# A state-space scan kernel: the two halves of its output product, run per chunk instead of per half sequence

## What was changed

The two steps "within" and "across" become one step "y" for each of the four chunks. A y step first does the four across products of its chunk, which now start the accumulation, then the four within products of the same chunk. The four y steps stand at places 0.25, 0.3, 0.6 and 0.8 of a step, where within stood at 0.25 and across at 0.6. Between the first and the second comes an xd step (four transposes), between the second and the third come a gate step, a scan, an xd, cb and var. The waits follow: the first y now also waits for cp, and each y for the state of the chunk before its own. The places that waited for within or across now wait for the last y of that step. TensorE's cb moves from -0.74 to -0.55, that is from between the first xd and the last scan of a step to behind the second xd. The matmuls are the same in number and shape.

```diff
--- before.py
+++ after.py
@@ -1573,7 +1573,7 @@
 
     AT = {
         "pe": {"raw": (-2.5, -2), "scan": (-1.1, -1, -0.8, -0.6), "xd": (-0.75, -0.6), "cp": (-0.2,),
-             "cb": (-0.74,), "st": (0.05,), "within": (0.25,), "across": (0.6,), "gate": (0.15, 0.3), "var": (1.45,),
+             "cb": (-0.55,), "st": (0.05,), "y": (0.25, 0.3, 0.6, 0.8), "gate": (0.15, 0.3), "var": (1.45,),
              "out": (1.85, 2.2)},
         "act": {"raw": (-2.45, -2), "silu": (-1.4, -1.2), "cb": (-0.5,), "gate": (0.15, 0.35),
              "square": (1.05, 1.1), "mean": (1.45,), "out": (1.95, 2.2)},
@@ -1673,7 +1673,7 @@
     def reader(st):
 
         c = st % 7 + 1
-        return st // 7 * 2 + c // 4
+        return st // 7 * 2 + c // 4, c % 4
 
     def wait_read(self, w):
 
@@ -1768,7 +1768,11 @@
                         t = e.matmul(S[32 * h:32 * h + 32, i, :], m.Bd[:, i, h, :],
                                      m.XD[:, 4 * c4 + i, h * 64:h * 64 + 64], start=True, stop=True)
                 t.then_inc(P.sem, 1)
-            elif kind == "within":
+            elif kind == "y":
+                i = step[2]
+                c = 4 * c4 + i
+                o = slice(c * 128, c * 128 + 128)
+                v = slice(i * 128, i * 128 + 128)
                 w.wait_ge(self.results, self.dn["cb", n])
                 w.wait_ge(self.pooled, self.gn["cb", n])
                 w.wait_ge(self.results, self.dn["xd", n, 0])
@@ -1776,30 +1780,19 @@
                 if n > 0:
                     w.wait_ge(self.results, self.dn["end", n - 1, 0])
                     w.wait_ge(self.results, self.dn["end", n - 1, 1])
-                for i in range(4):
-                    c = 4 * c4 + i
-                    v = slice(i * 128, i * 128 + 128)
-                    for h in range(4):
-                        r = slice(64 * (h % 2), 64 * (h % 2) + 64)
-                        t = e.matmul(net.PS[r, self.Y[h // 2], v], m.XD[:, c, h * 64:h * 64 + 64], m.LT[:, h, c, :],
-                                     start=(i == 0), stop=True, skip_group_check=True)
-                t.then_inc(P.sem, 1)
-            elif kind == "across":
-                w.wait_ge(self.results, self.dn["cp", n])
-                w.wait_ge(self.results, self.dn["h", n, 2])
-                for i in range(4):
-                    c = 4 * c4 + i
-                    if c == 0:
-                        continue
-                    o = slice(c * 128, c * 128 + 128)
-                    v = slice(i * 128, i * 128 + 128)
+                if c > 0:
+                    w.wait_ge(self.results, self.dn["cp", n])
                     w.wait_ge(self.results, self.dn[("h", n, i - 1) if i else ("h", n - 1, 3)])
                     H = m.H[self.state(n, i - 1) % 4]
                     for h in range(4):
                         q = slice(32 * h, 32 * h + 32)
                         r = slice(64 * (h % 2), 64 * (h % 2) + 64)
-                        t = e.matmul(net.PS[r, self.Y[h // 2], v], H[q, :], m.CP[q, o], start=False, stop=True,
-                                     skip_group_check=True)
+                        e.matmul(net.PS[r, self.Y[h // 2], v], H[q, :], m.CP[q, o], start=True, stop=True,
+                                 skip_group_check=True)
+                for h in range(4):
+                    r = slice(64 * (h % 2), 64 * (h % 2) + 64)
+                    t = e.matmul(net.PS[r, self.Y[h // 2], v], m.XD[:, c, h * 64:h * 64 + 64], m.LT[:, h, c, :],
+                                 start=(c == 0), stop=True, skip_group_check=True)
                 t.then_inc(P.sem, 1)
             elif kind == "var":
                 p = self.take(w, step, self.A)
@@ -1914,14 +1907,14 @@
                 h = step[2]
                 w.wait_ge(self.products, self.pn[step])
                 if n > 1:
-                    w.wait_ge(self.products, self.pn["within", n - 2])
+                    w.wait_ge(self.products, self.pn["y", n - 2, 3])
                 e.tensor_tensor_scan(m.LT[:, h, four, :].rearrange("p a b -> p (a b)"), self.bank(step, self.B),
                                      m.ident4, 0.0, ALU.mult, ALU.add).then_inc(D.sem, 1)
             elif kind == "xd":
                 c = c4 * 4 + 2 * step[2]
                 w.wait_ge(self.products, self.pn[step])
                 if n > 1:
-                    w.wait_ge(self.products, self.pn["within", n - 2])
+                    w.wait_ge(self.products, self.pn["y", n - 2, 3])
                 e.tensor_tensor(m.XD[:, c:c + 2, :].rearrange("p c (h d) -> p c h d", h=4),
                                 self.bank(step, self.B).rearrange("p (c h d) -> p c h d", c=2, h=4),
                                 m.dt[:, b * 8 + c:b * 8 + c + 2, 4 * g:4 * g + 4].unsqueeze(3).broadcast_to(
@@ -1930,7 +1923,7 @@
                 p = self.bank(step, self.B)
                 w.wait_ge(self.products, self.pn[step])
                 if n > 1:
-                    w.wait_ge(self.products, self.pn["across", n - 2])
+                    w.wait_ge(self.products, self.pn["y", n - 2, 3])
                     for i in range(4):
                         if not self.last_chunk(n - 2, i):
                             w.wait_ge(D, self.dn["h", n - 2, i])
@@ -1956,7 +1949,7 @@
                 st = self.state(n, i)
                 w.wait_ge(self.products, self.pn["st", n])
                 if st > 3:
-                    w.wait_ge(self.products, self.pn["across", self.reader(st - 4)])
+                    w.wait_ge(self.products, self.pn["y", *self.reader(st - 4)])
                 new, old = m.H[st % 4], m.H[(st - 1) % 4]
                 if c4 + i == 0:
                     e.tensor_copy(new, S[:, i, :]).then_inc(D.sem, 1)
@@ -1968,7 +1961,7 @@
             elif kind == "end":
                 s = step[2]
                 tile = 2 * g + s
-                w.wait_ge(self.products, self.pn["across", n])
+                w.wait_ge(self.products, self.pn["y", n, 3])
                 if n > 1:
                     w.wait_ge(self.products, self.pn["out", n - 2, 0])
                     w.wait_ge(self.products, self.pn["out", n - 2, 1])
```

## The program it belongs to

```python
xBC = silu(conv(xBC) + conv_b)
x, Bm, Cm = split(xBC)                  # x: B, L, 32, 64;  Bh, Ch: B, L, 32, 32
dt = softplus(dt + dt_bias)
a = exp(dt * -exp(A_log))
db = dt[..., None, None] * x[..., None] * Bh[:, :, :, None, :]
states = associative_scan(combine, (a, db), axis=1)[1]     # s_t = a_t * s_(t-1) + db_t
y = einsum('blhps,blhs->blhp', states, Ch) + D_param[None, None, :, None] * x
y = y.reshape(Bb, Ll, D_SSM) * silu(z)
yg = y.reshape(Bb, Ll, G, D_SSM // G)
y = (yg * rsqrt(mean(yg * yg, -1) + EPS)).reshape(Bb, Ll, D_SSM) * norm_w
return y @ W_out + b_out
```

## Where the time went without the edit

| | |
|---|---|
| median of 3 runs | 2833.8 us (2833.18 to 2836.31) |
| profiled execution, its own time | 2833.8 us |
| its span | 2832.1 us |
| TensorE busy (matmul) | 2672.8 us, 94% |
| TensorE weight load | 1713.3 us, 60% |
| VectorE busy | 1674.1 us, 59% |
| ScalarE busy | 1064.3 us, 38% |
| GpSimd busy | 928.0 us, 33% |
| first and last start of a within matmul | 1888.6 and 2474.9 us from the span's start |

### Its profile

The page is one execution under the profiler, slowest core; times in us unless marked ns, Lnnn a source line. Parts: engine busy times, 40 slices in busy tenths (PEclk is TensorE's granted clock), DMA queues, the critical chain, the costliest instruction groups (busy, mean ns, idle before and its releaser), DMA issues. The chain is left out here.

```text
span 2832.1 us, 35447 instructions
## 1 busy us (share of the span) xinstructions
PE 2672.8 (94%) x13556; PEld 1713.3 (60%) x13556; DVE 1674.1 (59%) x3449; ACT 1064.3 (38%) x1953; POOL 928.0 (33%) x898
## 2 busy tenths in 40 slices
PE   7988989999999999999999998979999999969996
PEld 4445445564556566566566566746666666746995
DVE  6776671216575563755753333578888898743333
ACT  2544552103444543444444112434444444322222
POOL 3221210003232231322321003526676776653004
PEclk8999999999999999999999998889999999969998
DMA  5222211013000000000000200000000000061223
GB/s 186 61 76 52 68 31 60 0 58 89 1 1 1 1 1 1 1 1 1 1 16 3 101 0 30 1 16 16 12 16 15 13 16 13 12 259 66 72 72 103
DMA packets 55961, 108.98 MB, mean 38 GB/s; under 512 B 8128, under 2 KB 32832, under 8 KB 54640
## 3 DMA queue, kind: packets, MB, share of 16 engines
q1 hardware_dynamic: 52720, 98.32, 11.0%
q0 software_dynamic: 3072, 8.39, 0.9%
HBM read 71.10 MB, written 27.00 MB: 35 GB/s over the span
## 5 line engine op out<-in xcount | busy, mean ns | idle before, releaser
L1229 PE MATMUL ps<-back 128*128 128x512 f32 x576 | 292.1, 596 | 0.3 <-ACT back L1270 0.3
L1270 ACT ACTIVATE back<-ps 128x512 f32<-128x512 f32 x288 | 170.0, 597 | 266.3 <-PE ps L1220 264.7
L1265 ACT ACTIVATE back<-ps,front 128x128 f32<-128x128 f32 (+7 forms) x256 | 188.9, 738 | 77.1 <-DVE front L1310 75.0
L1220 PEld LDWEIGHTS ps<-front,back 128*128 128x128 f32 x1152 | 140.9, 141 | 118.1 <-issue 94.7
L1353 POOL TENSOR_TENSOR back<-back 128x512 f32<-128x512 f32 x72 | 91.4, 1270 | 359.5 <-DVE back L1298 359.3
L1363 POOL TENSOR_SCALAR back<-back,front 128x128 f32<-128x128 f32 (+5 forms) x192 | 142.5, 745 | 191.3 <-DVE front L1329 188.6
L1310 DVE TENSOR_REDUCE front<-ps 128x1 f32<-128x128 f32 (+7 forms) x256 | 194.0, 758 | 8.8
L809 ACT ACTIVATE back<-ps 128x1024 f32<-128x1024 f32 (+1 forms) x192 | 150.9, 810 | 127.7 <-PE ps L721 127.2
L1918 DVE TENSOR_TENSOR_SCAN back<-ps,back 128x512 f32<-128x512 f32 x128 | 155.8, 1218 | 47.5 <-PE ps L1728 47.2
L1303 DVE TENSOR_TENSOR ps<-ps,front 128x128 f32<-128x128 f32 x256 | 76.1, 297 | 166.0 <-PE ps L1211 166.0
L1220 PE MATMUL ps<-front,back 128*128 128x128 f32 x1152 | 170.5, 273 | 3.4 <-DVE back L1335 3.4
(11 more groups left out here) (305 smaller groups left out, 5753.3 us busy)
## 6 DMA issues: line engine op xcount, KB each, us to landing
whole<-l_w SPq DMA_DIRECT2D x32, 512.0 KB, 14.0
front<-back SPq DMA_DIRECT2D x128, 64.0 KB, 2.0
rounded<-qh SPq DMA_DIRECT2D x28, 256.0 KB
rounded<-kh SPq DMA_DIRECT2D x56, 128.0 KB
xg<-front SPq DMA_DIRECT2D x1, 6016.0 KB, 31.6
front<-xg SPq DMA_DIRECT2D x47, 128.0 KB, 2.2
yg<-front SPq DMA_DIRECT2D x47, 128.0 KB, 1.7
front<-l_win SPq DMA_DIRECT2D x1, 4640.0 KB, 17.7
```

The lines of the kernel that those rows point to most:

```text
L1220: t = e.transpose(p[:, h * 128:h * 128 + 128], self.P[n % 2][:, h, j * 128:j * 128 + 128], net.ident)
L1229: e.matmul(PS[:, 7, :], self.V[:, j, G % 4 * 128:G % 4 * 128 + 128], self.turned(("turn", n, j)), start=(j == 0), stop=(j == qt)).then_inc ...
L1265: e.activation(self.P[n % 2][:, h, :nk], s[:, :nk], ACT.Exp, bias=st[:, 0, h:h + 1], scale=1.0, accum_out=st[:, 1, h:h + 1]).then_inc(A.se ...
L1270: e.activation(self.turned(step), self.bank(step), ACT.Copy).then_inc(A.sem, 1)
```

## Measured

Slower: a run takes 1.2% more time than it did.

| | before | after |
|---|---|---|
| first timing: median, lowest to highest (us) | 2833.49, 2829.98 to 2836.31 | 2868.55, 2855.11 to 2872.73 |
| second timing (us) | 2836.03, 2827.91 to 2839.71 | 2873.04, 2868.04 to 2873.84 |
| ratio, 95% interval, first timing | | 1.0118, 1.0094 to 1.0143 |
| ratio, 95% interval, second timing | | 1.0132, 1.0110 to 1.0155 |

What follows compares the result with a forecast made beforehand. The prediction took TensorE to bound the scan stage: 2834 us plus 23 us for further entries into within and across runs, less a little for weight loads under the running product, gave 2854 us; range 2832 to 2880 us.

Steps and rivals of the forecast that it cites:

- The bound: Scan stage: TensorE sets the pace, busy 99.94 of 100 us; VectorE, busy 86.18, has slack for a half-microsecond later end.
- The size: Within and across runs on TensorE: three more entries of each, at 0.10 and 0.14 us; 0.72 us a step, 23 us.
- The discount: TensorE weight loads: a little off the sum where the next weights load under the running product; 2854 us results.
- cb: TensorE's cb moved: alters only the order in which three PSUM banks come free, counted as nothing.
- The rival that was named: Scan stage: if stalls hide behind across products and shared banks, evener order and later cb return 12 us; faster 0.14.

## Afterwards

### Why the prediction was right, and where its terms were too small

**What the change costs.** The change cuts the 16 within products (128 rows by 64 columns of the array) and the 16 across products (32 by 64) of a step into four alternating runs each. TensorE sets the pace in this stage, 99.9 to 100 of 100 us busy before and after, so whatever it adds to its own program is added to the time. The main cause of the slower kernel is the changes of shape on TensorE: each costs about 0.15 us, and a step has 10.5 of them at these runs where it had 4. At each, the first weight load of the new shape begins together with its first product, instead of under the product ahead, and the load path is idle until then, for 0.17 us behind products of 128 columns. The Trainium skill, "TensorEngine Tiling (Array Packing)", section Key Properties, states that a change of tiling mode drains TensorE. The trace is in line with it: no load of a new shape starts under a product of the old one, and a change costs 0.15 to 0.18 us.

**What shows it.** With a step's products in two pieces instead of four (across of two chunks, then within of the same two) the kernel took 1.0019 times the time of before; with the split undone and only the move of cb left, 0.9975 times. With only the within products cut in four and the across products whole, so that no chunk's within run follows its across run, it took 1.0139 times, as much as the change (1.0118 and 1.0132); it has 9 changes of shape a step, and lost more to the clock than the change did. With the within products of another chunk behind each across run it took 1.0080 times, less than the change, but its scan stage, at full clock (half of the time at half clock taken off), was as long as with the change, 657.6 us: neither the chunk nor the addresses matter. Over the kernel with only cb moved, the stage at full clock grew by 11 us with 2 further changes a step, by 25.5 with 5 and by 32 with 6.5, which is 0.15 to 0.18 us for each; the means of all timed executions, taken to full clock in the same way, give 12, 27 and 31 to 32 us.

**The bound.** The prediction said that TensorE sets the pace and that VectorE has slack. Right: VectorE's wait for the last product of a step rose from 26.8 to 55.0 us, and TensorE waited for VectorE 3.0 us in all, 3.5 before. The slack has an end: with all across and within products of a step in one late piece TensorE did stand still for VectorE, 16.5 us at the transposes (xd), and the kernel took 2855.2 us, 17 more than before, with fewer changes of shape than before. By the means of all executions it is 21 us more: 7 at full clock, and 14 lost at half clock.

**The size.** The prediction put 0.10 us on each further within run and 0.14 on each further across run, 23 us in all, taken from what an uncut run takes over its even share. The cut runs themselves show (4 x 0.585 - 1.90) / 3 = 0.147 and (4 x 0.375 - 1.04) / 3 = 0.153 us. The prediction counted three further across runs in every step; the half of the steps whose first chunk has no across products get two, so that these prices make 26 us for 32 steps, and the prediction's own would have made 21. And the unit was wrong: a run that stands alone among other shapes pays on entering and on leaving, and a part falls on its neighbours. With a piece of within put between transposes and the products for the variance (var), the stretch grew by 0.78 us, of which 0.45 are its products; the other 0.33 are two changes. Counted so, by 6.5 changes a step, the split costs 32 us at full clock.

**The discount.** The prediction took a little off, because the next weights would load under the running product. Across a change of shape they do not: load and first product start together. For that discount no run shows a ground.

**cb.** The prediction counted its move as nothing. Alone it made the kernel faster, by 0.25% (0.05 to 0.45%): the stage at full clock fell from 631.8 to 625.7 us, and 28 of its steps, which both kernels ran wholly at full clock, took 528.0 us instead of 532.3. cb multiplies 32 rows by 128 columns; at its new place it stands directly ahead of across in 14 of 32 steps, which also works on 32 rows, and the across run of 24 behind it takes 0.81 us instead of 0.91 behind var. That this is all of the gain was not tested. It hides a part of the split's price: 32 - 6 = 26 us are the stage's growth at full clock. So the forecast came as near as it did partly by luck: a split priced too low and a gain counted as nothing cancel in part.

**The clock.** The prediction had no term for it. In the scan stage of one profile of the changed kernel 36.2 us ran at half clock against 24.6 before, of which half, 5.8 us, is lost; in another profile of it nothing is (24.7). Over all timed executions the changed kernel lost 108 us (first timing) and 114 us (second) to the clock, the kernel before 105 and 104. That short runs bring this on is not shown: with only within cut in four it was 120 us, but with two pieces 104, with the within products of another chunk 103, and with one late piece, whose runs are whole, 119.5.

**The sum.** In the second profile of the changed kernel, 39.2 us over that of before: 26.3 for the stage at full clock, 5.8 for its clock, 4.8 ahead of the stage and 2.3 behind it. The 4.8 us go with the clock too: 126.3 us ran at half clock ahead of the stage, against 116.1, and half of the difference is 5.1 us. Over all timed executions the change cost 28 us at full clock in both timings, and 3 and 9 us of clock. The prediction had a growth of 20 us, and 35 and 37 were measured: 8 us were missing in the price of the changes of shape less the gain of cb, the rest is the clock and the spread of single executions.

**The rival that was named,** 2822 us by a more even order and the later cb, was right that cb gives time back, 4 to 6 us of the 12 it asked for, and wrong about stalls hidden behind the last products: no other order of them brought time back.

### What to carry to other kernels

When TensorE is full, count the changes of shape in its program, not only its products: here each one, into or out of products that use a part of the array, cost about 0.15 us, a third of what four within products take by themselves (0.45 us). Keep products of one shape together as far as the waits of the other engines allow, and take the price of a cut from a cut run beside its neighbours, since the uncut run shows it too small. The opposite fault is near: gathered into one late block, the same products made the next engine late, and TensorE stood still for 16.5 us. Compare such kernels at full clock: here some 15 us of the difference between two orders lay in the clock alone.

### What was not expected of the hardware

- The load of a new shape is not pulled under the last product of the old one: matmul and load start together at each change, and the loads are idle until then, for 0.17 us behind products of 128 columns. Where the shape stays, loads started up to 0.43 us ahead of their matmul.
- Two products in a row that add to the same PSUM addresses cost no more than two that do not: runs of 0.37 and 0.59 us in both orders.
- The granted clock fell to half for 3.4 us at a time in a stretch in which TensorE was idle for less than 1 us in all, one to six times between 1925 and 2470 us in the kernels with split runs, and not once in the two with whole runs at their old places. With whole runs in one late piece, where TensorE did wait, it was at half clock for 34.1 us of that stretch.
